# Mamba pieces at other tiles, the last part sum flipped by PE, and splits and prologue products in another order

## What was changed

The tile numbers of many pieces move. In the last sequence the sixth part isn't added by a DMA: PE flips it onto the sums as a third operand. The gate, split, store and residual pieces between the stages change their order. In the first sequence the z products stand behind softplus, and the products of B and C between those of dt.

```diff
-    X_IN, Z_IN = ((10, 13, 16, 20), (49, 52, 56, 59))
-    OUT = (18, 19, 22, 24, 26, 27, 28, 29)
+    X_IN, Z_IN = ((10, 13, 16, 20), (49, 52, 56, 58))
+    OUT = (18, 19, 22, 23, 25, 26, 27, 28)
-    BC_IN = (38, 40, 41, 43)
-    U_FLIP = (45, 47, 51, 54)
-    XN_COPY, IN_COPY = ((2, 3), 1)
+    BC_IN = (37, 39, 40, 42)
+    U_FLIP = (45, 48, 51, 54)
+    XN_COPY, IN_COPY = ((4, 5), 1)
-    RSTD, RSTD2 = (48, 40)
+    RSTD, RSTD2 = (46, 39)
-    DELTA = (45, 48, 51, 57)
-    STATS, NORM = ((28, 31, 33, 35), (53, 55, 57, 62))
-    STATS2 = (27, 28, 31, 36)
+    DELTA = (43, 46, 49, 52)
+    STATS, NORM = ((30, 33, 35, 37), (53, 55, 57, 62))
+    STATS2 = (27, 28, 31, 35)
...
-    def z_at(s, c):
-        return Z_IN[c] if s > 0 else X_IN[-1] + MC * (c + 1)
+    def bc_at(s):
+        return BC_IN if s > 0 else (DT[0] + 1, DT[1] + 1, DT[2] + 1, DT[2] + 2)
+    def bc_copy_at(s):
+        return BC_COPY if s > 0 else DT[3]
+    def o_bank(s, j):
+        return 0 if s == SEQS - 1 and j >= 2 else 1
...
# GpSimd
-                if SUM_AT[k] == n:
+                if SUM_AT[k] == n and (m < SEQS - 1 or k < SUMS - 1):
...
-        for q in range(DC * NS):
-            residual(SEQS - 1, q)
-        run()
+        def last_residual():
+            for q in range(DC * NS):
+                residual(SEQS - 1, q)
+        run(last_residual)          # in FFN group 0, behind the products of f == 2
...
# ScalarE: the roots of the last sequence go to f == 2 of FFN group 0
-            if q == RSTD2:
+            if q == RSTD2 and s < SEQS - 1:
+                roots(s)
...
# VectorE, behind the last sequence
+        split(FIRST_SPLIT[0])
         for q in range(Y1[-1] + 1):
             tail(SEQS - 1, 1, q)
+        for name in FIRST_SPLIT[1:]:
+            split(name)
         early(101)
-        for name in FIRST_SPLIT:
-            split(name)
         early(103)
...
# PE
-                pe.wait_ge(part_added, 16 * SUMS * (s + 1))
+                last = s == SEQS - 1
+                pe.wait_ge(part_added, 16 * (SUMS * (s + 1) - last))
+                pe.wait_ge(part_ready, PS * (s + 1))
...
-                for k, acc in enumerate((y_acc, part_sum)):
+                accs = [y_acc, part_sum] + ([part[:, (SUMS * SEQS - 1) % 2]] if last else [])
+                for k, acc in enumerate(accs):
...
-                if j >= 2:
+                if j >= 2 and s < SEQS - 1:
                     pe.wait_ge(o_ready, 2 * s + 1)
...
         side_free()
-        for q in range(PIECES):
+        for q in range(ACC_FLIP[-1] + 1):
+            tail(SEQS - 1, 1, q)
+        first_base()                # the FFN's first gate product, base(0, 0, 0, 0)
+        for q in range(ACC_FLIP[-1] + 1, PIECES):
             tail(SEQS - 1, 1, q)
         run()
...
-EARLY_SPLIT = ("w_h", "a2")
+EARLY_SPLIT = ("w_h",)
-LAST_SPLIT = ("w_down",)
+LAST_SPLIT = ("w_down", "a2")
...
# silu_of and product of the FFN, first piece: the last part must have been flipped
-                act.wait_ge(mamba["part_added"], 16 * SUMS * SEQS)
+                act.wait_ge(mamba["part_added"], 16 * (SUMS * SEQS - 1))
+                act.wait_ge(mamba["acc_tp"], DC * SEQS)
```

More of the change, by code:

```diff
@@ L301, in sync, with last_store @@
         sp.dma_start(xr[:, :, :], x_v[SEQS - 1]).then_inc(xr_loaded, 16)
-        sp.wait_ge(x2_ready, SEQS)
-        sp.dma_start(x2_v[SEQS - 1], xr[:, :, :]).then_inc(x2_stored, 16)
-        sp.wait_ge(x2_stored, 16 * SEQS)
-        run()
+        def last_store():
+            sp.wait_ge(x2_ready, SEQS)
+            sp.dma_start(x2_v[SEQS - 1], xr[:, :, :]).then_inc(x2_stored, 16)
+            sp.wait_ge(x2_stored, 16 * SEQS)
+        run(last_store)
     def gpsimd(pool, ffn):
@@ L407, in gpsimd @@
             tail(SEQS - 1, 1, q)
-        for q in range(DC * NS):
-            residual(SEQS - 1, q)
-        run()
+        def last_residual():
+            for q in range(DC * NS):
+                residual(SEQS - 1, q)
+        run(last_residual)
     def scalar(act, ffn):
@@ L447, in prep @@
                                          scale=conv_w[:, c, TAPS - 1:TAPS]).then_inc(tap_ready, 1)
-                if q == z_at(s, c) + IN_COPY:
+                if q == Z_IN[c] + IN_COPY:
                     if begun(DC * (s - 2) + c + 1):
@@ L452, in prep @@
                     act.wait_ge(zin_done, DC * s + c + 1)
-                    nc.scalar.activation(zs[:, par, c], side[:, x_bank(s, c)], ACT.Copy).then_inc(z_raw_ready, 1)
+                    nc.scalar.activation(zs[:, par, c], side[:, 0], ACT.Copy).then_inc(z_raw_ready, 1)
             if q == SILU:
@@ L464, in prep @@
                 nc.scalar.activation(dt_raw[:, :], side[0:DTR, 0], ACT.Copy).then_inc(dt_raw_ready, 1)
-            if q == BC_COPY:
+            if q == bc_copy_at(s):
                 if begun(UNITS * (s - 1)):
@@ L507, in tail, with roots @@
                 act.wait_ge(oproj_done, 2 * s + k + 1)
-                nc.scalar.activation(o[:, 2 * k:2 * k + 2].rearrange("p j d -> p (j d)"), side[:, 1], ACT.Copy)\
-                    .then_inc(o_ready, 1)
-            if q == RSTD2:
[L511 to L514, removed]
+                nc.scalar.activation(o[:, 2 * k:2 * k + 2].rearrange("p j d -> p (j d)"), side[:, o_bank(s, 2 * k)],
+                                     ACT.Copy).then_inc(o_ready, 1)
+            if q == RSTD2 and s < SEQS - 1:
+                roots(s)
+        def roots(s):
+            act.wait_ge(mv2_done, TT * (s + 1))
+            nc.scalar.activation(lnv2[:, :], mv2[:, :, 1], ACT.Ln, bias=eps[:, 0:1]).then_inc(lnv2_done, 1)
+            act.wait_ge(lnv2_done, s + 1)
+            nc.scalar.activation(rstd2[:, :], lnv2[:, :], ACT.Exp, scale=-0.5).then_inc(rstd2_done, 1)
         def decay(m, par, n, i):
@@ L596, in scalar @@
                     split(name)
-        run()
+        run(lambda: roots(SEQS - 1))
     def vector(dve, ffn):
@@ L726, in tensor @@
     def tensor(pe, ffn):
-        early, side_free, run = ffn(pe)
+        early, side_free, first_base, run = ffn(pe)
         def mm(out, lhs, rhs, start, stop):
@@ L761, in prep @@
                         last.then_inc(xin_done, 1)
-                e = q - z_at(s, c)
+                e = q - Z_IN[c]
                 if e == 0:
[L764 to L769, removed]
+                    pe.wait_ge(relu_ready, DC * (s + 1))
+                    if begun(DC * s + c):
+                        pe.wait_ge(z_raw_ready, DC * s + c)
                 if e in range(MC):
-                    last = mm(side[:, x_bank(s, c)], w_in[:, e, DI + c * P:DI + (c + 1) * P], xn_t[:, e], e == 0, e == MC - 1)
+                    last = mm(side[:, 0], w_in[:, e, DI + c * P:DI + (c + 1) * P], xn_t[:, e], e == 0, e == MC - 1)
                     if e == MC - 1:
@@ L776, in prep @@
                 pe.wait_ge(xc_ready, s + 1)
-                if s == 0:
-                    pe.wait_ge(z_raw_ready, DC)
                 last = mm(side[0:DTR, 0], w_x[:, c, 0:DTR], xc[:, par, c], c == 0, c == DC - 1)
@@ L781, in prep @@
                     last.then_inc(dtr_done, 1)
-            if q in BC_IN:
-                j = BC_IN.index(q)
+            if q in bc_at(s):
+                j = bc_at(s).index(q)
                 if begun(2 * (s - 1)):
@@ L818, in tail @@
                     pe.wait_ge(y1_done, DC * s + c - 1)
-                for k, acc in enumerate((y_acc, part_sum)):
+                accs = [y_acc, part_sum] + ([part[:, (SUMS * SEQS - 1) % 2]] if last else [])
+                for k, acc in enumerate(accs):
                     for j in range(TT):
-                        last = nc.tensor.matmul(side[:, c % 2, j * P:(j + 1) * P], acc[:, j, c * P:(c + 1) * P],
-                                                ident[:, :], is_transpose=True, start=k == 0 and j == 0, stop=k == 1,
+                        flipped = nc.tensor.matmul(side[:, c % 2, j * P:(j + 1) * P], acc[:, j, c * P:(c + 1) * P],
+                                                ident[:, :], is_transpose=True, start=k == 0 and j == 0, stop=k == len(accs) - 1,
                                                 skip_group_check=True)
-                last.then_inc(acc_tp, 1)
+                flipped.then_inc(acc_tp, 1)
             if q in OUT:
@@ L828, in tail @@
                 pe.wait_ge(y1_done, DC * (s + 1))
-                if j >= 2:
+                if j >= 2 and s < SEQS - 1:
                     pe.wait_ge(o_ready, 2 * s + 1)
                 for c in (2 * half, 2 * half + 1):
-                    last = mm(side[:, 1, (j % 2) * DM:(j % 2 + 1) * DM], g[:, c, j * P:(j + 1) * P],
+                    last = mm(side[:, o_bank(s, j), (j % 2) * DM:(j % 2 + 1) * DM], g[:, c, j * P:(j + 1) * P],
                               w_out[:, c], c == 0, c == DC - 1)
@@ L1086, in ffn_phase @@
     NORM, NORM_OUT = 13, 6
-    CONSTANTS, CONSTANTS_OUT, SPLIT_EARLY = 15, 29, (28, 29)
+    CONSTANTS, CONSTANTS_OUT, SPLIT_EARLY = 15, 29, (28,)
     NORMALISE = (24, 25, 26, 27)
```

(33 more changed lines are left out.)

## What the kernel has to compute

```python
x = L0_attn_x                                   # (16, 512, 256) float32
x = x + _layernorm(mamba(_layernorm(x)))
x = x + _layernorm(ffn(_layernorm(x)))

def mamba(x):
    xc, z = split(x @ W_in.T)                   # 512 + 512 channels
    xc = silu(conv4(xc) + conv_b)
    dt, B, C = split(xc @ W_x.T)                # 64, 16, 16
    delta = softplus(dt @ W_dt.T + b_dt)
    h[t] = exp(delta * A) * h[t-1] + delta * B * xc      # 16 states
    y = sum_n(h * C) + Dp * xc
    return (y * silu(z)) @ W_out.T

def ffn(x):                                     # 8 experts of rank 16, top 2
    d1, d3 = 2 * (x @ A1.T) @ B1.T, 2 * (x @ A3.T) @ B3.T    # per expert
    act = silu(x @ w_gate.T + d1) * (x @ w_up.T + d3)
    return (weight * act) @ w_down.T + 2 * weight * (act @ A2.T) @ B2.T
```

## Where the time went without the edit

| | |
|---|---|
| median of 3 runs | 3139.98 us |
| profiled execution, its own time | 3139.97 us |
| its span | 3137.8 us |
| PE busy | 2904.7 us (93%) |
| VectorE busy | 2594.4 us (83%) |
| ScalarE busy | 2023.5 us (64%) |
| GpSimd busy | 1977.8 us (63%) |
| mean granted clock of PE | 0.98 |

### Profiler output for the unedited kernel

The page is one execution under the profiler, slowest core; times in us unless marked ns, Lnnn a source line. Parts: engine busy times, 40 slices in busy tenths (PEclk is TensorE's granted clock), DMA queues, the critical chain, the costliest instruction groups (busy, mean ns, idle before and its releaser), DMA issues.

```text
span 3137.8 us, 51573 instructions
## 1 busy us (share of the span) xinstructions
PE 2904.7 (93%) x17120; PEld 2316.2 (74%) x17120; DVE 2594.4 (83%) x3632; ACT 2023.5 (64%) x3299; POOL 1977.8 (63%) x2050
## 2 busy tenths in 40 slices
PE   6899999999999899989989779999999999999998
PEld 3677777777777777777777658888888888888886
DVE  3999999999999999999999976777777777777765
ACT  4878887888788788778878534444444444444443
POOL 1778788787878877787886534444444444444444
PEclk8999999999999999999999889999999999999999
DMA  1233333323333342333323330000000000000000
GB/s 45 55 65 78 68 75 75 82 61 75 75 74 69 75 86 57 75 75 70 73 65 78 85 109 14 21 21 21 21 21 21 21 21 21 20 18 16 24 14 21
DMA packets 67297, 161.36 MB, mean 51 GB/s; under 512 B 4128, under 2 KB 53536, under 8 KB 54240
## 3 DMA queue, kind: packets, MB, share of 16 engines
q0 software_dynamic: 13824, 100.67, 16.2%
q1 hardware_dynamic: 53216, 57.41, 5.7%
HBM read 40.62 MB, written 16.78 MB: 18 GB/s over the span
## 4 chain that ended last, share of the span: by engine, by line
PE 62%; POOL 10%; DVE 9%; issue 7%; ACT 5%; DMA 1%; POOLq 0%; DVEq 0%; ACTq 0%
PE bx_ps L1609 19%; PE side L730 9%; PE bx_ps L735 8%; PE ht_ps L735 8%; POOL v L379 5%; PE ht_ps L1609 5%; PE side L1613 5%; PE bx_ps L1613 4%; DVE h L661 3%; PE side L821 2%; POOL delta L327 1%; ACT tap L444 1%; DVE y_acc L647 1%; POOL work_b L329 1%; POOL part_sum L366 1%
## 5 line engine op out<-in xcount | busy, mean ns | idle before, releaser
L661 DVE TENSOR_TENSOR_SCAN h<-da,bx_ps 128x512 f32<-128x512 f32 x1024 | 1222.1, 1208 | 112.0 <-PE ht_ps L735 59.5
L379 POOL TENSOR_SCALAR v<-u_t,bc 128x512 f32<-128x512 f32 x1024 | 711.9, 789 | 248.4 <-PE bx_ps L735 184.7
L1227 POOL TENSOR_TENSOR f_aw<-f_a,f_rw_all 128x512 f32<-128x512 f32 x256 | 336.9, 1316 | 656.4 <-DVE f_a L1561 373.1
L735 PE MATMUL ht_ps<-ident,h 128*128 128x128 f32 x4096 | 641.0, 280 | 73.6 <-DVE y_acc L647 48.5
L522 ACT ACTIVATE da<-delta,a_neg 128x512 f32<-128x512 f32 x1024 | 699.7, 719 | 4.9 <-DVE h L661 4.7
L735 PEld LDWEIGHTS bx_ps<-ident,v 128*128 128x128 f32 x4096 | 499.0, 145 | 274.2 <-issue 138.8
L735 PE MATMUL bx_ps<-ident,v 128*128 128x128 f32 x4096 | 639.4, 280 | 42.5 <-POOL v L379 42.5
L735 PEld LDWEIGHTS ht_ps<-ident,h 128*128 128x128 f32 x4096 | 477.1, 144 | 120.7 <-DVE h L661 59.3
L1567 DVE TENSOR_TENSOR f_a_parts<-f_a,f_a_parts 128x512 fp32r<-128x512 f32 x256 | 248.1, 969 | 218.8 <-ACT f_a_parts L1341 218.6
L647 DVE SCALAR_TENSOR_TENSOR y_acc<-ht_ps,bc,y_acc 128x512 f32<-128x512 f32 x512 | 371.6, 726 | 1.7 <-PE ht_ps L735 1.6
L540 ACT ACTIVATE part<-ht_ps,bc 128x512 f32<-128x512 f32 x384 | 262.2, 683 | 129.2 <-PE ht_ps L735 124.5
(11 more groups left out here) (190 smaller groups left out, 4647.4 us busy)
## 6 DMA issues: line engine op xcount, KB each, us to landing
part_sum<-part POOLq DMA_DIRECT2D x96, 1024.0 KB, 7.1
xs<-in_x SPq DMA_DIRECT2D x16, 512.0 KB, 8.5
xr<-in_x SPq DMA_DIRECT2D x16, 512.0 KB, 3.9
x_between<-xr SPq DMA_DIRECT2D x16, 512.0 KB, 2.9
f_xg<-x_between SPq DMA_DIRECT2D x16, 512.0 KB, 3.9
f_xr<-x_between SPq DMA_DIRECT2D x16, 512.0 KB, 4.8
out<-f_o SPq DMA_DIRECT2D x16, 512.0 KB, 2.9
w_in<-in_w_in SPq DMA_DIRECT2D x1, 1024.0 KB, 5.9
```

The costliest lines, as they stand in the source:

```text
L379: nc.gpsimd.tensor_scalar(v[:, n % 2, j], u_t[:, par, j], bc[:, par, j, n:n + 1], 1.0, ALU.mult, ALU.mult).then_inc(v_ready, 1)
L661: nc.vector.tensor_tensor_scan(h[:, n % 2, i], da[:, n % 2, i], bx_ps[i][:, :], 0.0, ALU.mult, ALU.add).then_inc(scan_done, 1)
L735: last = nc.tensor.transpose(out[:, i * P:(i + 1) * P], b, ident[:, :])
L1227: nc.gpsimd.tensor_tensor(aw[:, k], a[:, k], rw_all[par][:, k], ALU.mult).then_inc(aw_step, 1)
```

## Measured

Faster: a run takes 1.0% less time than it did.

The changed kernel took 3105.72 us (median of 4 runs, 3103.14 to 3108.08), the kernel before 3138.66 us (median of 4 runs, 3137.34 to 3146.97): a ratio of 0.9895, 95% interval 0.9882 to 0.9907. The profiled execution shows 34.0 us less span.

What follows compares the result with a forecast made beforehand. The prediction took VectorE to set the pace in the Mamba stage, with larger gains where one chain is waited for. Its terms, 14 between the stages, 5 prologue and 7 steady, summed to 26 us: 3114 us, range 3100 to 3127.

Steps and rivals of the forecast that it cites:

- The steady term: Mamba sequences: GpSimd's delta products spread over four states win 0.5 us per sequence, 14 times: 7 us.
- VectorE's 7.4 us idle per sequence: Mamba stage: VectorE busy 820.6 of 880 us over eight sequences, so other tiles can win only 7.4 us per sequence.
- The reason given for the delta products: Steady part: products spread over four states, the last no longer behind the u flip needing it; part of the 7 us.
- Between the stages: Mamba to FFN: no wait for the last part sum, gate products back to back, second bank, less added costs: 14 us net.
- the 10.4 of the wait: Between the stages: without the last DMA sum, flips start near 1833.5 instead of 1843.86: 10.4 us.
- some 4 us of cost: Between the stages: four more flips per chunk (about 0.45 us each time), a 2.3 us weight split, a2's split.
- back-to-back gate products: Between the stages: GpSimd, free of the DMA wait, runs the gate products without gaps; no size given.
- a second bank: Between the stages: it saves one wait for a copy; no size given.
- The prologue: Before the first scan: z moved behind softplus starts the dt products near 30, 6.7 us, less about 2: 5 us net.
- The z products that now stand between the u flips: Prologue: standing there and ahead of the first bx flips, they give back about 2 us.
- The way to the slower side: GpSimd's state 13 (about 8 us) exceeds a 7 us state, losing 2 us per sequence, 30 in all: about 3151 us.

## Afterwards

### Why the prediction was right in direction and range, and short on the steady part

**Main cause.** The kernel went from 3138.7 to 3105.7 us, and the largest gain that one line gives is in the steady part: GpSimd's four delta products moved from tiles 45, 48, 51, 57 to 43, 46, 49, 52. With that line alone, the kernel before took 3123.8 instead of 3139.0 us; with that line alone put back, the changed kernel took 3122.9 instead of 3105.7 us. A sequence is 16 states of four tiles. Before, state 12 (tiles 48 to 51) held two delta products, GpSimd came late to the fourth, and PE, which works in program order, stood at the u flip of tile 54 for 0.91 us (1.09 with the line put back in the changed kernel). VectorE's scans, which set the pace, waited for the bx_ps that PE makes behind that flip. The scans of state 13 took 6.0 us with the old numbers and 5.1 with the new. With the line alone moved in the kernel before, the period of sequences 3 to 8 fell by 1.06 us, 0.91 of it in state 13 and 0.17 in state 14. The second cause is the DMA sum between the stages, 8.2 us (below).

These gains don't add up freely. With all moved tile numbers put back and the rest of the change kept, the kernel took 3116.1 us, 10.4 over the changed one, less than the 17.1 of the delta products alone. So beside the old delta numbers the other new tile numbers cost some 7 us; what they do beside the new ones no run shows alone. What isn't a tile number (the prologue, the last sum, the order between the stages) took the kernel before from 3140.4 to 3116.1 us.

**The steady term, forecast at 7 us, measured 19.2.** This is the step that was mis-sized: "of VectorE's 7.4 us idle per sequence I expect 0.5 back, 14 times". From first to last scan the kernel went from 1758.3 to 1739.1 us. The period of an undisturbed sequence fell by 1.0 to 1.1 us (109.3 to 108.2), some 15 us over 14 sequences. (In the fifteenth GpSimd has delta products, but no norms beside them, and state 13 took 5.1 us in both kernels.) The wait could have been read as a price from the trace of the kernel before. Its row of waits from 400 to 1280 us, eight sequences (total us, times, longest):

```profile
PE side L735 <- POOL work_b L329: 6.9, 8, 0.9
```

That is 0.87 us a sequence, in a stretch where VectorE waits for PE, and state 13 became shorter by as much.

**What else is in the 19.2.** With all tile numbers put back the changed kernel took 1751.3 us from first to last scan, not 1758.3. Of the remaining 7.0 us, 5.5 lie in six late sequences of the kernel before, the ninth to the fourteenth, and mostly in the scans of tiles 6 and 7. At tile 6 PE flips the sums of the sequence before, and waits for the sixth part sum, a DMA. From issue to landing that took 8.1 to 8.3 us in sequences 2 to 8 and 8.4 to 9.0 in 9 to 15, and in each of these 14 the flip began 0.1 us after the landing. Why it landed later there is open. In three of the six the granted clock of PE fell to half as well: in the eleventh and fourteenth at tile 6, in the twelfth at tile 3. What that costs shows beside the thirteenth, which waited as long at full clock. PE in the kernel before, first the eleventh sequence, which took 111.4 us, then the thirteenth, 109.9 us:

```profile
1166.12 0.63 PE L821 MATMUL side<-ident,y_acc 128*128 128x128 f32 x4 [1.19 <-issue]
...
1167.29 1.06 PE L735 MATMUL bx_ps<-ident,v 128*128 128x128 f32 x4
```

```profile
1387.46 0.63 PE L821 MATMUL side<-ident,y_acc 128*128 128x128 f32 x4 [1.37 <-issue]
...
1388.36 0.60 PE L735 MATMUL bx_ps<-ident,v 128*128 128x128 f32 x4
```

The same shows in the ninth sequence of two kernels that differ in the fourth delta product's tile only. First the changed kernel, then the one with that product at tile 57 (columns as in the window rows above):

```profile
936.00:939.00 3.00, 3.00 (x16) 3.00 (x15) 1.36 (x3) 0.04 (x1) 2.92 (x4) 0.50 0.01 2
```

```profile
935.00:938.00 3.00, 3.00 (x29) 3.00 (x28) 2.15 (x4) 1.21 (x3) 2.92 (x4) 1.00 0.01 3
```

At a granted clock of 0.50 (1.2 GHz) PE did 16 matmuls in 3 us, at 1.00 (2.4 GHz) 29, and VectorE was busy 1.36 instead of 2.15 us; the ninth sequence took 110.3 instead of 108.8 us. The changed kernel with the input copies or with the DMA sum put back fell to half there too, and took 110.3 and 110.4 us. Ahead of that stretch PE had worked 6.93 of 10.4 us in the kernel that fell and 6.86 of 10.3 us in the one that did not. The Trainium skill, "TensorE: Matmul & The Clock Gate", section "Part 1: The HAM clock gate", says that the gate that goes by PE's activity has just these two levels; by that rule, the trace agrees, with only 0.5 and 1.0 in its records.

The half clock need not cost: in the early sequences (2 to 8) the kernel before fell to half at tile 3 in each, and the changed kernel with the old tile numbers in none, and both took 109.3 to 109.5 us. At half clock PE came to the flip of the sums when the part sum had just landed; at full clock it came early and waited 0.7 to 1.0 us there.

The kernel before had 12 half-clock stretches in its steady part, the changed one 3, two of them in the last sequence. What ended the others is open, and it isn't the tile numbers alone: with all of them put back there were none in sequences 2 to 8 and six in 9 to 14. Neither putting the delta products back (1 stretch) nor putting the input copies back (2) brought them back.

**The reason given for the delta products was wrong in its second half.** The prediction gave two: the products are "spread over four states", and the last of them is "no longer behind the u flip that needs it". With the last one alone back at tile 57 the kernel took 3106.2 us, the same as with it at 52: u was ready 0.1 us before the flip wanted it. What the spreading does shows in GpSimd's timeline of the fifth sequence, from its first v of state 12 on. First the kernel before, then the changed kernel with the fourth product alone put back:

```profile
574.34 2.70 POOL L379 TENSOR_SCALAR v<-u_t,bc 128x512 f32<-128x512 f32 x4 [1.49 <-PE bx_ps L735]
577.02 1.26 POOL L327 TENSOR_TENSOR delta<-work_b,work_a 128x512 f32<-128x512 f32 x1
...
579.61 1.28 POOL L327 TENSOR_TENSOR delta<-work_b,work_a 128x512 f32<-128x512 f32 x1
```

```profile
566.89 2.70 POOL L390 TENSOR_SCALAR v<-u_t,bc 128x512 f32<-128x512 f32 x4
570.64 1.27 POOL L338 TENSOR_TENSOR delta<-work_b,work_a 128x512 f32<-128x512 f32 x1 [1.05 <-ACT work_a L502]
```

From the start of that v to the end of the fourth u it was 19.1 us before, with two delta products in state 12, and 17.7 us with one, 1.05 of it a wait for ScalarE. The v of state 12 began 75.5 and 75.9 us behind the sequence's first scan, so the whole shift of the fourth u comes from this state. No run put the first three products back with the fourth at tile 52, so it isn't shown that they alone would cost the 15 to 17 us.

**Between the stages, forecast at 14 us net, measured 11.2.** The wait for the last part sum went as forecast: the flips began 0.2 us behind the last y_acc product instead of 10.4. With the last part summed by the DMA again the kernel took 3113.9 us, 8.2 more, and the flips waited for 9.3 us. So the DMA's wait is most of this term (8 to 10 of the 11.2 us), and the new order of splits, gate and output products brought little beside it: with the DMA sum put back and the new order kept, the stretch behind the last scan took 1309.0 us against 1310.2 before. Of the forecast's 14 us only the 10.4 of the wait and some 4 us of cost had a price; the gain of back-to-back gate products and of a second bank had none. Between the first flip and the FFN's first up product, where that order works, it was 18.3 us instead of 20.7. Three rows of the changed kernel hint at what held it back. PE stood 2.17 us at the FFN's first gate product, now ahead of the output product, until VectorE had split b_gate. The four gate products of GpSimd took 5.99 us (1.5 each; 1.27 before), and the split of w_up on VectorE 3.37 us instead of 2.28, with 1.2 us of it beside the last of those products. That the two engines slow each other is argued, not tried. The part sums usually land after 7.0 us, but beside the weight loads it was 14.5 us before and 13.1 with the DMA sum put back. The Trainium skill, "DMA: Bandwidth & Descriptors", section "Anatomy of one DMA — SWDGE (gpsimd) path", gives a fit of 2.0 us and the bytes at 436 GB/s, which makes an estimate of 4.4 us for this 1 MB; the measured 7.0 and 13 to 14.5 us decide.

**The prologue, forecast at 5 us net.** The dt products start at 29.1 instead of 36.7 us, and the first scan at 65.7 instead of 69.3. The z products that now stand between the u flips took back 2.6 us, where the forecast had 2: the u flips began 6.4 us sooner (50.2 instead of 56.7), the first bx flip 3.8 (64.2 instead of 68.0). The six profiles with the new order have their first scan at 63.4 to 65.7 us (mean 64.4), the two with the old one at 69.3 and 70.4: about 5.5 us. No run put this part back alone.

**The way to the slower side did not come.** GpSimd's state 13, with four v, a delta pair and two norms, was feared to take about 8 us, longer than VectorE's state. It did take 8.0 us (575.41 to 583.38 in the changed kernel), but GpSimd works ahead of VectorE there: with the new tiles the four scans of state 13 took 5.1 us, and VectorE had none of its waits in them.

### What to carry to other kernels

When pieces are put into the tiles of a loop by hand, look at the in-order engine that consumes them: read from the trace how long it waits at the piece and what stands behind it, and spread the producer's pieces evenly over the states ahead, since the one that comes late can be late because of its neighbours. Put one tile number back at a time, and then all together: here two of the moves put back alone did nothing, the four delta products together 17 us, and all tile numbers together 10. At the end of a loop, a sum by DMA that is hidden in the steady part stands open, and TensorE can add the operand in the accumulation that follows anyway.

### What the runs showed of the hardware that was not expected

- A half-clock stretch of PE came without a long pause: PE had been busy for 2.34 of the 4.00 us up to 1161 us, waited 1.70 us for v, 0.74 us for y_acc and 1.19 us at the flip of the sums, and stood at half clock from 1166.7 us for 3.4 us. In the kernel before, sequences 11 and 14 fell so at tile 6, while 10 and 13, with the same waits for v and y_acc and longer ones at the flip (1.61 and 1.37 us), did not.
- What it costs depends on its place: nothing in sequences 3 to 7 of the kernel before, where PE would have waited for a DMA anyway, and 1.4 to 1.5 us in sequences 11 and 14 (111.4 and 111.3 us, against 109.9 in the thirteenth).
- The same DMA, one 1 MB part sum added in a sequence's state 0, took 8.1 us from issue to landing in early sequences of the kernel before and up to 9.0 us in late ones. The flip that needed it began 0.1 us after each of these landings.
